# The third layer's gates move into its attention, its second expert product is turned, and the statistics after it move into the experts

### Which function is being tuned?

```python
xn = _layernorm(x)
x = x + _L2_attn_ref(xn, ...) + _L2_ffn_ref(xn, ...)

def _L2_ffn_ref(x, gate_w, fc1_w, fc1_b, geglu_mult, fc2_w, fc2_b, ...):
    scores = jax.nn.softmax(xt @ gate_w.T, axis=-1)
    topk_w, topk_idx = jax.lax.top_k(scores, 3)
    topk_w = topk_w / (jnp.sum(topk_w, axis=-1, keepdims=True) + 1e-20)
    comb = jnp.zeros((T, E), xt.dtype).at[jnp.arange(T)[:, None], topk_idx].add(topk_w)
    h = jnp.einsum('td,efd->etf', xt, fc1_w) + fc1_b[:, None, :]
    xh, g = (h[..., :F], h[..., F:])
    a = gelu(g) * xh * geglu_mult[:, None, :]
    yexp = jnp.einsum('etf,edf->etd', a, fc2_w) + fc2_b[:, None, :]
    y = jnp.einsum('etd,te->td', yexp, comb)
    ...                               # the shared expert, the same without a gate
    return y + ys
```

### What does the change do?

- `top_gates` is gone from the third layer. The attention's VectorE queue has its steps on 128 x 120 elements for each batch, a few after each of the query tiles 1 to 6; TensorE turns the batch's gates after its last tile, ScalarE copies them out, and SyncE stores them and spreads the first chunk's over all partitions.
- The experts' weights are loaded while the attention runs, and GpSimd multiplies the second weights there.
- `l2_experts` takes the place of `experts`: GpSimd multiplies the hidden values of the 15 routed units by the gates (spread over the partitions by a transfer for each chunk), and the second product has the weights standing and 512 tokens as columns; all 17 units and the biases are summed in PSUM. ScalarE copies the sum out, TensorE turns it back in four parts, VectorE adds it to x.
- The statistics are taken chunk by chunk in the experts' loop. The shared units come first in each chunk.

```diff
+class Statistics:
...
+    def take(self, v, k):
+
+        for t in range(CH):
+            ins = v.bn_stats(self.six[:, k * CH + t, :], self.of[:, k * CH + t, :])
+        ins.then_inc(self.taken, 1)
+
+    def aggregate(self, v, k):
+        v.wait_ge(self.taken, k + 1)
+        for t in range(CH):
+            ins = v.bn_aggr(self.mv[:, k * CH + t, :], self.six[:, k * CH + t, :])
+        ins.then_inc(self.aggregated, 1)
...
+def l2_experts(pr):
...
+        with nc.Block() as block:
+            @block.sync
+            def _(sp):
+                sp.wait_ge(m2.stored, B * 16)
+                for k in range(1, NC):
+                    if k >= 2:
+                        sp.wait_ge(gated, (k - 1) * NR)
+                    sp.dma_start(gb[k % 2][:], pr.gates_dram[0:NR, k * CW:(k + 1) * CW].unsqueeze(0)
+                                 .broadcast_to([P, NR, CW])).then_inc(spread[k % 2], 16)
+
+            @block.gpsimd
+            def _(pool):
+                for n in range(UNITS):
+                    if not routed(n):
+                        continue
+                    k = n // NE
+                    pool.wait_ge(spread[k % 2], (k // 2 + 1) * 16)
+                    pool.wait_ge(hid_ready, n + 1)
+                    if n >= HID:
+                        pool.wait_ge(y_part, n - HID + 1)
+                    pool.tensor_tensor(hidg[:, n % HID], hid[:, n % HID], gb[k % 2][:, n % NE - NS], ALU.mult)\
+                        .then_inc(gated, 1)
+
+            @block.vector
+            def _(v):
+                def gate_linear(n):
+
+                    v.wait_ge(gelu_done, n + 1)
...
+                    out = hid if routed(n) else hidg
+                    v.scalar_tensor_tensor(out=out[:, n % HID], in0=h_ps(n), scalar=b1[:, n % NE, 0:1],
+                                           in1=gel[:, n % 2], op0=ALU.add, op1=ALU.mult).then_inc(hid_ready, 1)
+
+                def add(k):
+                    v.wait_ge(y_back, k + 1)
+                    x = pr.X[:, k * CH:(k + 1) * CH, :]
+                    v.tensor_tensor(x, x, back_ps.rearrange("p (t d) -> p t d", d=D), ALU.add).then_inc(x_added, 1)
...
+                st.prepare(v)
+                for n in range(UNITS):
+                    gate_linear(n)
+                    if n > NE:
+                        if n % NE == 6:
+                            add(n // NE - 1)
+                        elif n % NE == 8:
+                            take(n // NE - 1)
+                        elif n % NE == 10:
+                            st.aggregate(v, n // NE - 1)
+                add(NC - 1)
+                take(NC - 1)
+                st.aggregate(v, NC - 1)
+                st.finish(v, twice=True)
...
+            @block.tensor
+            def _(pe):
+                def first(n):
+                    if n >= 2:
+                        pe.wait_ge(gelu_done, n - 1)
+                        pe.wait_ge(hid_ready, n - 1)
+                    x = pr.xt[:, n // NE * CW:(n // NE + 1) * CW]
+                    pe.matmul(h_ps(n), w1[:, n % NE, 0:P], x, start=True, stop=True)
+                    pe.matmul(g_ps(n), w1[:, n % NE, P:2 * P], x, start=True, stop=True).then_inc(h_sum, 1)
+
+                def second(n):
+                    k = n // NE
+                    if routed(n):
+                        pe.wait_ge(gated, routed_to(n))
+                    else:
+                        pe.wait_ge(hid_ready, n + 1)
+                    if n % NE == 0 and k >= 2:
+                        pe.wait_ge(y_kept, k - 1)
+                    pe.matmul(y_ps(k), w2[:, n % NE], hidg[:, n % HID], start=n % NE == 0, stop=False)\
+                        .then_inc(y_part, 1)
...
+                for n in range(UNITS):
+                    if n + 2 < UNITS:
+                        first(n + 2)
+                    second(n)
+                    if n % NE == NE - 1:
+                        sum_biases(n // NE)
+                    if n % NE == 4 and n > NE:
+                        turn_back(n // NE - 1)
+                turn_back(NC - 1)
...
+                sp.dma_start(orow[:], d["order"][:, 0:NE]).then_inc(order_loaded, 16)
+                m2.load(sp, d, experts_loaded)
+                sp.dma_start(mult[:], d["m2_mult"]).then_inc(experts_loaded, 16)
+                for b in range(B):
+                    sp.wait_ge(gates_kept, 1 + 2 * (b + 1))
+                    sp.dma_start(pr.gates_dram[0:NE, b * N:(b + 1) * N], m2.gt[0:NE, b * N:(b + 1) * N])\
+                        .then_inc(m2.stored, 16)
+                    if b == 0:
+                        sp.wait_ge(m2.stored, 16)
+                        sp.dma_start(m2.gb0[:], pr.gates_dram[0:NE, 0:CW].unsqueeze(0).broadcast_to([P, NE, CW]))\
+                            .then_inc(m2.spread0, 16)
...
+                def pick(c, i):
+                    among = left if i else gp
+                    chosen = eq if i else gate
+                    c.link(v.reduce_max(gm[:], among[:], AX))
+                    v.sem_inc(pr.gate_v, 1)
+                    c.link(v.tensor_tensor(key[:], among[:], bc(gm[:], NE), ALU.is_ge))
+                    v.sem_inc(pr.gate_v, 1)
+                    c.link(v.tensor_tensor(key[:], key[:], order[:], ALU.mult))
+                    v.sem_inc(pr.gate_v, 1)
+                    c.link(v.reduce_max(gm[:], key[:], AX))
+                    v.sem_inc(pr.gate_v, 1)
+                    c.link(v.tensor_tensor(chosen[:], key[:], bc(gm[:], NE), ALU.is_equal))
+                    v.sem_inc(pr.gate_v, 1)
...
                         if t:
                             finish(t - 1)
+                        if t == 1:
+                            shift_logits(b, c)
+                        elif t == 2:
+                            soften(b, c)
+                        elif 3 <= t < 3 + TOP:
+                            pick(c, t - 3)
+                        elif t == 3 + TOP:
+                            weigh(b, c)
...
+                def turn_gates(b):
+
+                    pe.wait_ge(gates_ready, b + 1)
+                    for t in range(TPB):
+                        mm = pe.transpose(pr.ps[0:ROWS, 4 + t // CH, t % CH * P:(t % CH + 1) * P], gs[:, t], pr.idf[:])
+                    mm.then_inc(gates_turned, 1)
...
                     project(TPB - 1)
+                    turn_gates(b)
                     pe.wait_ge(chunk_kept, b * CB + CB)
                     pe.sem_inc(batch_done, 1)
...
-        l2_attention(pr)
-        pr.end()
-        top_gates(pr, 15, 3, True)
-        pr.end()
-        experts(pr, "m2", 17, 128, True)
-        pr.end()
+        with ExitStack() as layer:
+            pr.m2 = ExpertWeights(pr, layer, "m2", 17, 2, 17)
+            l2_attention(pr)
+            pr.end()
+            l2_experts(pr)
+            pr.end()
         with ExitStack() as layer:
             pr.x1 = pr.sb(layer, "x1", [P, NT, D])
-            pr.rstd2 = pr.sb(layer, "rstd2", [P, NT])
-            statistics(pr, twice=True)
-            pr.end()
```

More of the change, by code:

```diff
@@ L73, in sem, with carry @@
         return self.stage[-1]
+    def carry(self, name):
+        self.names += 1
+        return self.nc.alloc_semaphore(f"{name}_{self.names}")
     def end(self):
@@ L254, in _, with __init__, prepare, root @@
                     nc.scalar.activation(nrm[:], ssq[:], ACT.Sqrt, bias=eps[:]).then_inc(std_done, 1)
+class Statistics:
+    def __init__(self, pr, ctx, of):
+        self.pr, self.of = pr, of
+        self.six = pr.sb(ctx, "six_statistics", [P, NT, 6])
+        self.mv = pr.sb(ctx, "mean_and_variance", [P, NT, 2])
+        self.eps = pr.sb(ctx, "eps", [P, 1])
+        self.std = pr.sb(ctx, "std", [P, NT])
+        self.inner = pr.sb(ctx, "inner_variance", [P, NT])
+        self.set_up = pr.sem(ctx, "eps_ready")
+        self.taken = pr.sem(ctx, "statistics_taken")
+        self.aggregated = pr.sem(ctx, "aggregated")
+        self.rooted = pr.sem(ctx, "rooted")
+        self.inverted = pr.sem(ctx, "inverted")
+    def prepare(self, v):
+        v.memset(self.eps[:], 1e-5).then_inc(self.set_up, 1)
+    def take(self, v, k):
[7 more added lines that the diff above has]
+        ins.then_inc(self.aggregated, 1)
+    def root(self, act, twice=False):
+        act.wait_ge(self.set_up, 1)
+        act.wait_ge(self.aggregated, NC)
+        act.activation(self.std[:], self.mv[:, :, 1], ACT.Sqrt, bias=self.eps[:]).then_inc(self.rooted, 1)
+        if twice:
+            act.wait_ge(self.inverted, 3)
+            act.activation(self.std[:], self.inner[:], ACT.Sqrt, bias=self.eps[:]).then_inc(self.rooted, 1)
+    def finish(self, v, twice=False):
+        v.wait_ge(self.aggregated, NC)
+        v.tensor_copy(self.pr.mean[:], self.mv[:, :, 0])
+        v.wait_ge(self.rooted, 1)
+        v.reciprocal(self.pr.rstd[:], self.std[:]).then_inc(self.inverted, 1)
+        if twice:
+            v.wait_ge(self.inverted, 1)
```

(204 more changed lines are left out.)

5 lines of the change are left out of this document (removed).

### Where does the old version spend its time?

One profiled execution on the slowest core, in us unless ns is written; L12 is line 12 of the kernel. 1 busy time (PEld: TensorE's weight loads), 2 busy tenths in 40 slices (PEclk: granted clock), 3 DMA queues, 4 the chain that ended last, 5 costly groups with the idle time before them and its releaser, 6 DMA issues. The chain is left out here.

```text
span 3056.6 us, 57175 instructions
## 1 busy us (share of the span) xinstructions
PE 2393.0 (78%) x16697; PEld 1435.3 (47%) x16697; DVE 1967.2 (64%) x4943; ACT 1000.3 (33%) x1746; POOL 1176.2 (38%) x1710
## 2 busy tenths in 40 slices
PE   3585999999999944879688839999576588888657
PEld 1352444444444413657466626666344366666425
DVE  5896667666666645445566646666588677777451
ACT  2322444444444411334222212222122144444212
POOL 3556888888888810000111100000035334344221
PEclk9796999999999966989799969999878699999869
DMA  2240111111111142000000010000012233333330
GB/s 67 72 104 31 45 44 44 44 43 41 43 44 40 40 131 74 0 15 0 23 0 0 0 45 1 0 0 0 12 45 69 81 119 127 125 127 126 110 96 28
DMA packets 101829, 157.10 MB, mean 51 GB/s; under 512 B 13527, under 2 KB 41230, under 8 KB 101230
## 3 DMA queue, kind: packets, MB, share of 16 engines
q1 hardware_dynamic: 95126, 145.30, 15.2%
q10 hardware_dynamic: 6624, 10.82, 1.3%
HBM read 99.59 MB, written 56.49 MB: 51 GB/s over the span
## 5 line engine op out<-in xcount | busy, mean ns | idle before, releaser
L720 POOL TENSOR_SCALAR one_hot<-places,slot 128x256 bf16<-128x256 f32 x512 | 462.2, 923 | 13.4 <-POOL slot L717 13.4
L808 DVE CUSTOM_DVE_ANT_0 masked_scores<-banks,band_mask 128x384 bf16<-128x384 f32 (+1 forms) x512 | 253.9, 523 | 195.5 <-PE banks L915 150.4
L1452 DVE SCALAR_TENSOR_TENSOR sums<-banks,gates_chunk,sums 128x128 f32<-128x128 f32 x800 | 224.2, 343 | 76.1 <-PE banks L1525 76.0
L1417 POOL TENSOR_TENSOR x<-x,sums 128x512 f32 x16 | 20.3, 1270 | 626.2 <-DVE sums L1452 626.2
L1513 PE MATMUL banks<-xn_turned,w 128*128 (+1 forms) x400 | 209.5, 607 | 63.6 <-DVE w L1426 42.7
L1525 PEld LDWEIGHTS banks<-w,hidden 128*128 128x128 f32 x1600 | 207.8, 192 | 91.1 <-issue 80.1
L1525 PE MATMUL banks<-w,hidden 128*128 128x128 f32 x1600 | 214.3, 277 | 5.7 <-DVE hidden L1435 4.3
L2715 ACT ACTIVATE p_windowed<-banks 128x512 f32<-128x512 f32 (+1 forms) x256 | 146.0, 571 | 167.8 <-PE banks L2785 159.2
L2639 POOL TENSOR_SCALAR_AFFINE_SELECT p_windowed<-p_windowed 128x512 f32<-128x512 f32 x128 | 81.6, 637 | 273.2 <-ACT p_windowed L2715 273.2
L1435 DVE SCALAR_TENSOR_TENSOR hidden<-banks,b,gelu 128x512 f32<-128x512 f32 x136 | 102.0, 750 | 131.1 <-ACT gelu L1491 131.1
L972 PE MATMUL banks<-p_local,v_banded 128*32 128x384 f32 (+2 forms) x1280 | 177.8, 407 | 0.0
(11 more groups left out here) (411 smaller groups left out, 5443.1 us busy)
## 6 DMA issues: line engine op xcount, KB each, us to landing
head_sums<-sums SPq DMA_DIRECT2D x128, 256.0 KB, 2.0
q_stack<-q_parts SPq DMA_DIRECT2D x128, 144.0 KB
k_stack<-k_parts SPq DMA_DIRECT2D x128, 144.0 KB
value_sums<-head_sums SPq DMA_DIRECT2D x40, 256.0 KB, 4.3
inverses<-inverse_denominators ACTq DMA_DIRECT2D x40, 256.0 KB
q_linear<-q_parts SPq DMA_DIRECT2D x64, 144.0 KB
k_linear<-k_parts SPq DMA_DIRECT2D x64, 144.0 KB
gates_by_unit<-turned_gates SPq DMA_DIRECT2D x32, 256.0 KB
```

Of the source, the lines that this page charges most:

```text
L720: ins = pool.tensor_scalar(hot[u][:, t], places[:], slot8[:, t:t + 1], None, ALU.is_equal)
L808: v.tensor_tensor_reduce(out=seen[:, t, lo:hi], in0=query_ps(G_LOC[t])[:, lo:hi], in1=mask[:, lo:hi], scale=1.0, scalar=LOW, op0=ALU.add, ...
L1452: ins = v.scalar_tensor_tensor(out=acc[:, u, t], in0=pr.ps[:, 4 + n % 2, t * D:(t + 1) * D], scalar=gc[:, u, t, e:e + 1], in1=acc[:, u, t] ...
```

### How fast was the old version?

| | us |
|---|---|
| median of 3 runs (lowest to highest) | 3052.09 (3051.19 to 3056.04) |
| the profiled execution's own time | 3058.33 |
| its span in the trace | 3056.6 |
| TensorE busy, of the span | 2393.0 (78%) |
| VectorE busy | 1967.2 (64%) |
| GpSimd busy | 1176.2 (38%) |
| ScalarE busy | 1000.3 (33%) |

### Faster or slower?

Faster: a run takes 1.4% less time than it did.

The changed kernel took 3011.56 us in the median of four runs (3010.14 to 3013.82), the kernel before, run beside it, 3053.49 (3051.19 to 3056.04): a ratio of 0.9863, 95% interval 0.9846 to 0.988. That is 41.9 us less.

A forecast was written before the change was run, and what follows sets the result against it. TensorE was taken to bound the experts' loop, at 2.61 us a unit. Gains at hand-over, loop and tail were summed to 58 us, less 20 in the attention, stated as net 40: 3012 us, range 2992 to 3030.

The forecast's parts named there:

- 37.5 at the hand-over: Between the attention's last addition and the experts' first product: TensorE's 41.6 us standstill shrinks to about 4, saving 37.5 us.
- one or two for the clock: Experts' first products: no longer as slow as 2.04 us for two records against 1.02 in the loop, saving 1-2 us.
- 10 in the loop: Experts' loop, first product to last: 380 us become some 369 with the fill, 10 less.
- 9.5 in the tail: Behind the last product: 18.5 us until the next stage issues loads shrink to about 9, saving 9.5.
- the cost of 20 in the attention: Attention over four batches: half the small VectorE steps show, plus the gates' turning, costing 20 us.
- the longer chain through GpSimd: Experts' loop: it, not TensorE, paces units; at 3.0 us each 53 us lost, time near 3075; slower given 0.04.
- the sum of 369: Experts' loop: 136 units at 355 us, per chunk one bias product and turning back (1.75 us), with the fill.
- The turned product itself: Experts' second product: turned, it moves as many columns, so its 0.89 us to the next product hardly shrinks.
- The last addition, one chunk's statistics and the roots: Tail behind the experts' last product: these need about 9 us of the former 18.5.
- 9 us of small steps a batch: Attention's VectorE queue: 29 small steps a batch, some 0.3 us each with its wait, 9 us in all.
- half of it to show: Attention: half of the small steps' 9 us a batch lengthens it, where the query tiles are short.
- 1 us for the turning: Attention: turning the gates adds 1 us per batch.

### Why was the prediction right?

Forecast were 3012 us, 40 less than before; the median is 3011.56, 41.9 less. That it came so close is in part luck. The gains as stated (37.5 at the hand-over with one or two for the clock, 10 in the loop, 9.5 in the tail) less the cost of 20 in the attention make 38 or 39, not 40; and loop, tail and attention all came out larger than they were put (15.1, 11.3 and 23.5 us), so that the errors cancel: the gains are 65.4 us and the cost 23.5.

**What made the kernel faster.** Three moves share the 41.9 us, and a fourth brings next to nothing.

- Loading the experts' weights beside the attention saves 13.5 us. With the load put back behind the attention, the hand-over (from the attention's last addition to the experts' first product) grew from 2.6 to 16.1 us, and the attention stayed as long (318.8 us against 318.6).
- The new experts' loop saves 15.1 us between its first product and the end of the last second product. That is not the turning of the second product, as the run with four parts shows (below); what is left is the rest of the change there: GpSimd multiplies the gates into the hidden values, PSUM sums all units, and the shared units come first. No run puts these back; their part is read from the traces alone.
- The statistics inside the loop save 11.3 us in the tail (from the last second product's end to the next stage's first issue). Put back as a stage they lengthened the tail by 12.3 us, and the loop did not become shorter.
- Choosing the gates within the attention saves the remaining 25.5 us of the hand-over (39.0 less 13.5, by subtraction) and costs 23.4 us in the attention: with the choice left out, the attention fell from 318.6 to 295.2 us, where it had been before the change (295.1). The net of that move is 2 us.

**The hand-over: right (37.5 for 39.0 us).** It was to shrink from 41.6 us to about 4: the last batch's turning (1.8), two copies (1.2) and a barrier. It shrank to 2.6. The turning took 1.04 us and ended before the last addition did (1782.91 against 1783.11), so that only the copies (1.06 us) and 1.5 us to the first product behind them remain. One or two us more were to come from a higher clock. The first four products took 5.2 us and not 6.1: their granted clock was 0.61 of full speed over the first 4.4 us, and 0.50, the lower of its two levels (1.2 GHz), from 1786.1 to 1789.5. TensorE had stood still for 2.8 us before them. In the kernel before, the first 5.2 us ran at 0.50, after 42.7 us without a product.

**The loop: right in kind, too small (10 for 15.1 us).** The unit stayed with TensorE; the longer chain through GpSimd, which was named as the strongest way to a slower kernel, stayed hidden, as a product there takes 1.27 us and two other units lie between. The mis-sized term is the unit: 136 of them were put at the old 2.61 us, 355 us in all, and repeat every 2.575, 350 us, since the second product shrinks from 0.89 to 0.86 us. The fixed cost of a chunk was put at 1.75 us for a bias product and a turning back, and is 1.68 (45.46 less 17 times 2.575); but seven of them, 11.8 us, and not eight, 14 us, lie between the first product and the last second product. The remaining 3.5 us are the loop's start and end, for which the sum of 369 left nothing.

Against the kernel before, 13.4 of the 15.1 us lie in three places. A chunk takes 45.46 us, before 46.59: seven times 1.13, 7.9 us. From the first product to the first second product it is 6.9 us, before 10.7. And a second stretch of slow clock is gone: from 1816 to 1820 the granted clock was 0.57, after TensorE had waited 2.13 us, and what takes 2.16 us elsewhere in the loop (1864.43 to 1866.59) took 3.85 there, 1.7 more. Rows of TensorE in the kernel before, from that stretch and from the boundary of a chunk:

```profile
1817.44 1.91 PE L1515 MATMUL banks<-xn_turned,w 128*128 x2
...
1863.44 1.15 PE L1525 MATMUL banks<-w,hidden 128*128 128x128 f32 x8 [0.23 <-DVE hidden L1435]
...
1866.15 0.60 PE L1534 MATMUL banks<-ident_f,gates_chunk 128*17 128x128 f32 x4
```

At each boundary the second product came some 0.5 us late, behind VectorE (1863.44), and TensorE turned the chunk's gates, 0.44 us (1866.15 to 1866.59). Both are gone.

**The turned product itself: no gain of its own.** The prediction said that it hardly shrinks. With the second product put back into four parts, loop and tail together take 373.4 us, against 372.7 turned and 399.0 before. The smaller unit saves 0.60 us a chunk (17 times 0.035), and the turning back costs 0.43 of it; a chunk is 45.65 us one way and 45.46 the other. The last chunk's copy and turning back lengthen the tail besides, by some 1.4 us once (2152.2 to 2153.6).

**The tail: right, slightly small (9.5 for 11.3 us).** The last addition, one chunk's statistics and the roots were put at 9 us; with the last chunk's bias product, copy and turning back ahead of them they take 7.2.

**The attention: right in sum (20 for 23.5 us), wrong in its parts.** The working was 9 us of small steps a batch, half of it to show, where the query tiles are short, and 1 us for the turning; that makes 22 us over four batches, not 20. Half did show: the steps held VectorE for some 12.5 us a batch (29 of them, 0.43 us from start to start), and a batch became some 5.9 us longer (23.5 over four). But three parts were wrong. A step was dearer than assumed, where 0.3 us with its wait was put. The turning costs nothing: with the choice left out and the turning kept, the attention is as long as before. Between batches TensorE waits for VectorE's additions and the next normalization in any case; from the last projection to the next batch's first turning it is 4.20 us in the kernel before,

```profile
1545.81 0.71 PE L2154 MATMUL banks<-wo,out_turned 128*128 128x128 f32 x4 [0.55 <-ACT out_turned L2076]
1550.01 0.84 PE L2094 MATMUL banks<-ident_f,xnc 128*128 128x128 f32 x4 [3.49 <-DVE xnc L1979]
```

and 4.19 in the changed kernel, with the gates' turning inside:

```profile
1549.46 0.71 PE L2520 MATMUL banks<-wo,out_turned 128*128 128x128 f32 x4 [0.55 <-ACT out_turned L2425]
...
1553.65 0.84 PE L2459 MATMUL banks<-ident_f,xnc 128*128 128x128 f32 x4 [2.60 <-DVE xnc L2318]
```

And most of the delay falls on the longer tiles. The timeline of the changed kernel, in the first batch, from tile 3 into tile 4:

```profile
1515.19 0.28 DVE L2280 TENSOR_TENSOR key<-gate_prob,gate_max 128x120 f32<-128x120 f32 x1
...
1515.62 0.28 DVE L2282 TENSOR_TENSOR key<-key,order 128x120 f32<-128x120 f32 x1
...
1516.91 0.28 DVE L2292 SCALAR_TENSOR_TENSOR left<-gate,gate_prob 128x120 f32<-128x120 f32 x1 [0.15 <-DVE gate L2286]
...
1517.42 0.89 DVE L2350 COPY prob_turned<-banks 128x512 f32<-128x512 f32 x2 [0.22 <-DVE left L2292]
...
1518.16 0.77 PE L2503 MATMUL banks<-ident_f,prob 128*128 128x128 f32 x5 [1.59 <-DVE prob_turned L2350]
```

TensorE turns the first head's probabilities from 1514.51 and needs their bank emptied before it can turn the second head's; VectorE is still choosing, and its copy begins at 1517.42. TensorE stands still for 1.59 us there, for 1.35 and 0.65 in the next two tiles, and for 0.70 and 0.44 in the two tiles before. A mean busy share of 14.69 of 20 us had looked like room for VectorE; but its queue runs in order, and the copies behind the steps are on TensorE's path.

A step is 0.28 us long. The Trainium skill (VectorE: DVE Perf Modes, section The TRN2 errata) gives (N+151)/0.96 ns for a 32-bit `tensor_tensor`, checked there at 512 and 2048 columns. An estimate by it for 120 columns is 282 ns, and the trace agrees with 282 to 285; it leaves the distance between two steps open.

### What carries over to other kernels?

A step moved from a place where an engine stands still into a stage that this engine fills is worth its old time less what it does to the queue that it joins; here 25.5 us of choosing became 23.4 us of a longer attention, 19.7 of them as TensorE's waits for copies. Look for the instruction behind the inserted steps on the same queue and for who waits for it, not for the engine's mean busy share. The moves that cost nothing where they went were transfers beside the attention and steps on a queue whose next products are not awaited (statistics in a loop that TensorE bounds).

### What had not been expected of the hardware

Chained VectorE steps inside the loop of batches, where each waits for a count that depends on the loop's register and a second semaphore is incremented in between, start 0.43 us apart at a length of 0.28: a gap of 0.15 us. The same kind of chain outside of a loop, with constant counts, in the kernel before, started 0.69 us apart at a length of 0.65, a gap of 0.04; the step ahead of this one began at 1767.34:

```profile
1768.03 0.66 DVE L1863 TENSOR_TENSOR lg<-lg,m 128x480 f32<-128x480 f32 x1
```

Which of the two, the register's wait or the second semaphore, makes the gap was not tried. The Trainium skill (VectorE: DVE Perf Modes, section The DRAIN you can't avoid) reports for eight copies that a semaphore after each cost nothing extra. The chain outside of the loop is near that; the one in the loop shows a gap of 0.15 us behind each step.

Turning four 128 x 128 blocks of 32-bit floats took 0.43 us in the experts' loop, from its start to that of the next product. Four products of that size took 0.89 us with the second product not turned. The trace has four records for the one and eight for the other.
